# Vision tower on eight cores: clock-keeping products removed, class-row product split, first affine folded into a copy, last gates moved

### What is the reference?

```python
h = L0_tok_ref(log_dt, inv_A_real, A_imag, B_ri, x, 256)     # (32, 256, 256)
h = concatenate([broadcast(cls_tok), h], axis=1)
h = h + attn(layernorm(h))   # xn = ln_w * norm(x) + ln_b; q, k, v = xn @ Wq, Wkv; 16 heads of 64;
                             # rmsnorm of q and k; softmax(q k^T) v; @ Wo
h = h + ffn(layernorm(h))    # s = x @ Win + bin; g = sum_i relu(s * W1_i + b1_i) * W2_i + b2, i < 16; g @ Wout + bout
```

### Which lines change?

- `direction(1)`, one of the two products of class directions, moves from the preamble's end to behind the barrier.
- The class row's output product (`wo`, 8 products) is issued in two halves: one behind the first image's transposes, one behind attention slot 0 with the small `scc` product. Its readers follow at attention slot 2 and 3.
- For the first image the transposes take the normalised tokens without the affine; the affine is applied per partition in VectorE's copy out of PSUM (two instructions instead of one). GpSimd's affine of the untransposed tokens is done at front slot 7; its only reader left is the `xb` job of the class row.
- Front jobs of the first image: `kt0` goes ahead of `v00`, `kt1` and `k10` one slot later. In later images the first half of the keys is scaled at front slot 3 instead of 2.
- 13 of the 16 gates of image 2 go to slots 16 to 19, which are walked behind the last image's slots, or spread thinner.
- All `keep_clock` products are removed.

```diff
-    def tensor(self, pe):
+    def tensor(self, pe, part):
...
+        half = PAIRS // 2
+        if part == 0:
+            self.direction(1)
+        if part == 1:
+
+            pe.wait_ge(self.directions_ready, 1)
+            for c in range(LC):
...
+            last.then_inc(self.turned, 1)
+        if part in (1, 2):
+            for c in range((part - 1) * half, part * half):
+                last = mm(psum[7][0:HEADS, 0:DIM], blocks[:, 3, c, :], wt.wo[:, c, :], start=(c == 0), stop=(c == PAIRS - 1))
+        if part == 2:
+            for c in range(PAIRS):
+                last = mm(psum[7][0:HEADS, DIM:DIM + 1], blocks[:, 2, c, :], self.ones[:, :], start=(c == 0),
+                          stop=(c == PAIRS - 1))
+            last.then_inc(self.class_done, 1)
...
             cls.direction(0)
-            cls.direction(1)
...
-               ("u", 1, "dve"), ("rs0", 1, "dve"), ("v00", 1, "dve"), ("kt0", 2, "dve"), ("v01", 3, "dve"),
-               ("kt1", 3, "dve"), ("k10", 4, "act"), ("k11", 5, "act"), ("qt2", 6, "dve"), ("qt3", 6, "dve"),
+               ("u", 1, "dve"), ("rs0", 1, "dve"), ("kt0", 2, "dve"), ("v00", 2, "dve"), ("v01", 3, "dve"),
+               ("kt1", 4, "dve"), ("k10", 5, "act"), ("k11", 5, "act"), ("qt2", 6, "dve"), ("qt3", 6, "dve"),
...
-SCALE_SLOTS = [(1, 7)] + [(2, 10)] * (BATCHES - 1)
+SCALE_SLOTS = [(1, 7)] + [(3, 10)] * (BATCHES - 1)
...
+FIRST_AFFINE_SLOT = 7
+CLASS_SLOTS = {0: 2, 2: 3}
...
-    {13: range(0, 5), 14: range(5, 10), 15: range(10, MI)}, {10: range(0, MI)}]
+    {13: (0,), 14: (1,), 15: (2,), 16: range(3, 7), 17: range(7, 10), 18: range(10, 13), 19: range(13, MI)}, {10: range(0, MI)}]
...
-SPARE_XT, SPARE_SCORES, SPARE_Z2, SPARE_LAST = 5, 5, [2] * (BATCHES - 1) + [3], 12
...
-        order += [("back", BATCHES - 2, HEADS + slot), ("back", BATCHES - 1, slot), ("gates", BATCHES - 1, slot),
+        order += [("back", BATCHES - 2, HEADS + slot), ("back", BATCHES - 1, slot),
+                  ("gates", BATCHES - 2, HEADS + slot), ("gates", BATCHES - 1, slot),
...
-            def keep_clock(bank, n):
-
-                for _ in range(n):
-                    mm(bank[:, :], wt.w16[0][:, 0, 0:P], wt.w16[0][:, 0, 0:512], start=True, stop=True)
-
...
-                    wait(pe, s["xn_ready"], b, 1, 1)
+                    if b.add:
+                        wait(pe, s["xn_ready"], b, 1, 1)
+                    else:
+                        wait(pe, s["z_ready"], b, TT, TT)
...
-                    ins = nc.vector.tensor_copy(xnt[:, :, :].rearrange("p c t -> p (c t)"), bank[:, :])
-                    fs.did(ins)
+                    if b.add:
+                        fs.did(nc.vector.tensor_copy(xnt[:, :, :].rearrange("p c t -> p (c t)"), bank[:, :]))
+                    else:
+
+                        for c in range(LC):
+                            fs.did(ts(xnt[:, c, :], bank[:, c * SEQ:(c + 1) * SEQ], ln_w[:, c:c + 1], ln_b[:, c:c + 1],
+                                      ALU.mult, ALU.add))
```

More of the change, by code:

```diff
@@ L182, in direction @@
         last.then_inc(self.directions_done, 1)
-    def tensor(self, pe):
+    def tensor(self, pe, part):
         mm, psum, wt, blocks = self.nc.tensor.matmul, self.psum, self.wt, self.blocks
[L186 to L206, removed]
-        copy, psum, wt = self.nc.vector.tensor_copy, self.psum, self.wt
[L208 to L215, removed]
@@ L217, in wait_copied @@
-    def wait_copied(self, eng):
-        eng.wait_ge(self.copied, 3)
+        half = PAIRS // 2
[4 more added lines that the diff above has]
+            for c in range(LC):
+                for which in range(2):
+                    lo = (2 * c + which) * HEADS
+                    last = self.nc.tensor.transpose(psum[1][:, lo:lo + HEADS], self.directions[:, which, c * P:(c + 1) * P],
+                                                    wt.ident[0:HEADS, 0:HEADS])
+            last.then_inc(self.turned, 1)
@@ new lines, in tensor, with scalar @@
+        if part in (1, 2):
[6 more added lines that the diff above has]
+            last.then_inc(self.class_done, 1)
+    def scalar(self, act, part):
+        if part == 3:
+            act.wait_ge(self.class_done, 1)
+            self.nc.scalar.activation(self.wt.wo[:, :, :], self.wt.wo[:, :, :], ACT.Copy,
+                                      scale=self.wt.unscale[:, 1:2]).then_inc(self.wo_scaled, 1)
@@ new lines, in vector @@
+    def vector(self, dve, part):
+        copy, psum, wt = self.nc.vector.tensor_copy, self.psum, self.wt
+        if part == 0:
+            dve.wait_ge(self.directions_done, 2)
+            copy(self.directions[:, :, :].rearrange("p a n -> p (a n)"), psum[7][0:HEADS, :]).then_inc(self.directions_ready, 1)
+        if part == 1:
+            dve.wait_ge(self.turned, 1)
+            copy(wt.w[:, :, UC:UC + 2 * HEADS],
+                 psum[1][:, 0:2 * LC * HEADS].rearrange("p (c n) -> p c n", c=LC)).then_inc(self.copied, 1)
+        if part == 3:
+            dve.wait_ge(self.class_done, 1)
+            copy(wt.z[:, :], psum[7][0:HEADS, 0:DIM]).then_inc(self.copied, 1)
+            copy(wt.scc[:, :], psum[7][0:HEADS, DIM:DIM + 1]).then_inc(self.copied, 1)
@@ L222, in preamble_program, with wait_copied @@
+    def wait_copied(self, eng, n):
+        eng.wait_ge(self.copied, n)
 def preamble_program(nc, psum, wt, ins, tokens, cls):
@@ L970, in schedule @@
         order.append(("front", 0, slot))
+        if slot == FIRST_SLOT:
+            order.append(("class", 0, 1))
     for b in range(BATCHES):
@@ L973, in schedule @@
             order.append(("attention", b, slot))
+            if b == 0 and slot in CLASS_SLOTS:
+                order.append(("class", 0, CLASS_SLOTS[slot]))
             if b == BATCHES - 1:
@@ L1290, in images @@
             work = {"attention": attention, "front": front_work, "back": back_work, "pre": pre_work, "gates": gates,
-                    "rows": lambda b, slot: rows(eng, slot), "class": lambda b, slot: directions(eng)}
+                    "rows": lambda b, slot: rows(eng, slot), "class": lambda b, part: directions(eng, part)}
             for kind, image, slot in ORDER:
@@ L1341, in pre_work, with affine @@
                     half_power(rstd[:, :], mv[:, :, 1], s["rstd_ready"])
-                if slot == AFFINE_SLOT:
+                if slot == AFFINE_SLOT and b.add:
                     wait(pool, s["z_ready"], b, TT, TT)
[L1345 to L1349, removed]
+                    affine(b)
+            def affine(b):
+                wn, bnn = (t[:, :].unsqueeze(1).to_broadcast([P, TT, DIM]) for t in (wt.ln_w, wt.ln_b))
+                xv = xn[b.parity][:, :, :]
+                step.did(pool.tensor_tensor(xv, xv, wn, ALU.mult))
+                step.settle()
+                pool.tensor_tensor(xv, xv, bnn, ALU.add).then_inc(s["xn_ready"], 1)
             def root(b, half, which, dst, ready):
@@ L1361, in front_work @@
             def front_work(b, slot):
+                if b.add == 0 and slot == FIRST_AFFINE_SLOT:
+                    front.wait_ready(pool, b, "xt")
+                    affine(b)
                 for half in range(2 if b.add < BATCHES else 0):
@@ L1390, in _ @@
             mm, tr = nc.tensor.matmul, nc.tensor.transpose
-            def keep_clock(bank, n):
-                for _ in range(n):
-                    mm(bank[:, :], wt.w16[0][:, 0, 0:P], wt.w16[0][:, 0, 0:512], start=True, stop=True)
             def scores(b, h):
                 par, pair = b.parity, h // 2
-                if b.add == 0 and h == 0:
-                    keep_clock(psum[4], SPARE_SCORES)
                 if h % 4 == 0:
@@ L1471, in front_job @@
                     if name == "k00":
-                        if b.add == 0:
-                            keep_clock(psum[4], SPARE_XT)
                         front.wait_copied(pe, b, "xt")
@@ L1480, in front_job @@
                 elif name == "u":
-                    cls.wait_copied(pe)
+                    cls.wait_copied(pe, 1)
                     for t in range(TT):
@@ L1525, in front_job @@
                     front.wait_copied(pe, b, "pc")
+                    wait(pe, s["xn_ready"], own, 1, 1)
                     for c in range(LC):
@@ L1568, in back_job @@
                     j = int(name[2])
+                    if b.add == 0 and j == 0:
+                        cls.wait_copied(pe, 3)
                     if b.add == BATCHES - 1 and j == 0:
@@ L1585, in back_job @@
                 elif name == "z2t":
-                    keep_clock(bank, SPARE_Z2[b.add])
                     wait(pe, s["z2_ready"], b, 1, 1)
@@ L1600, in back_job @@
                 elif name == "y":
-                    if b.add == BATCHES - 1:
-                        keep_clock(bank, SPARE_LAST)
                     wait(pe, s["gates_ready"], b, 1, 1)
@@ L1737, in _ @@
             at = Steps(dve, s["attn_step"])
+            ln_w, ln_b = (wt.cols[:, COL[n]:COL[n] + LC] for n in ("ln_w", "ln_b"))
```

### What does the profiler show before the change?

One profiled execution on the slowest core, in us unless ns is written; L12 is line 12 of the kernel. 1 busy time (PEld: TensorE's weight loads), 2 busy tenths in 40 slices (PEclk: granted clock), 3 DMA queues, 4 the chain that ended last, 5 costly groups with the idle time before them and its releaser, 6 DMA issues.

```text
span 366.7 us, 8680 instructions; the slowest of 8 cores (362.7 to 366.7 us)
## 1 busy us (share of the span) xinstructions
PE 306.2 (84%) x3189; PEld 225.9 (62%) x3189; DVE 290.0 (79%) x868; ACT 238.8 (65%) x618; POOL 129.1 (35%) x114
## 2 busy tenths in 40 slices
PE   2795479798995899789999878979997999969965
PEld 1795374364663677567677556757775777845632
DVE  6799986644969878987796899798789997876376
ACT  4796462243956878866666888775699885585114
POOL 6599980352290340740343074033305300100020
PEclk9999999997989999999999999999999999988988
DMA  7991022630000000000000000000000000000000
GB/s 174 327 335 59 2 75 73 60 28 1 2 0 2 4 0 2 2 0 4 2 0 2 3 3 0 2 3 29 2 3 1 2 2 3 31 0 2 0 29 30
DMA packets 9105, 11.86 MB, mean 32 GB/s; under 512 B 4820, under 2 KB 7128, under 8 KB 8936
## 3 DMA queue, kind: packets, MB, share of 16 engines
q1 hardware_dynamic: 8920, 11.28, 11.4%
q10 hardware_dynamic: 144, 0.03, 0.0%
HBM read 9.21 MB, written 2.10 MB: 31 GB/s over the span
## 4 chain that ended last, share of the span: by engine, by line
PE 47%; DVE 21%; ACT 8%; issue 5%; POOL 1%; DVEq 0%; ACTq 0%
PE bank L1478 9%; PE bank L1549 6%; PE bank L1439 5%; PE bank L1424 5%; DVE i_pt L1771 4%; DVE i_scaled L1756 4%; PE bank L1501 4%; PE bank L1410 4%; PE bank L1492 3%; DVE i_g L1985 2%; ACT i_pt L1640 2%; PE bank L1122 1%; ACT i_e L1624 1%; DVE i_ss L1909 1%; PE bank L1577 1%
## 5 line engine op out<-in xcount | busy, mean ns | idle before, releaser
L1624 ACT ACTIVATE i_e<-bank,i_nb,i_rq 128x256 f32<-128x256 f32 x128 | 71.3, 569 | 3.7 <-DVE i_scaled L1756 3.6
L1756 DVE TENSOR_SCALAR_CACHE_REDUCE i_scaled<-bank,i_nrq,i_nru 128x256 f32<-128x256 f32 x128 | 64.2, 539 | 1.4 <-PE bank L1410 1.2
L1640 ACT ACTIVATE i_pt<-bank 128x512 f16<-128x512 f32 x64 | 38.6, 604 | 28.6 <-PE bank L1424 28.6
L1771 DVE TENSOR_TENSOR i_pt<-bank,i_pt 128x512 f16<-128x512 f32 x64 | 43.9, 686 | 14.5 <-ACT i_pt L1640 14.5
L1478 PE MATMUL bank<-k_w,i_xnt 128*128 128x512 f16 x192 | 48.9, 394 | 6.6 <-DVE i_xnt L1846 5.3
L1358 POOL TENSOR_TENSOR i_rk<-i_ss,k_half 128x16 f32<-128x16 f32 x8 | 23.3, 2907 | 78.6 <-DVE i_ss L1914 78.6
L1439 PE MATMUL bank<-i_v,i_pt 128*128 128x64 f16 x768 | 33.9, 195 | 20.3 <-DVE i_pt L1771 20.2
L1439 PEld LDWEIGHTS bank<-i_v,i_pt 128*128 128x128 f16 x768 | 27.5, 99 | 35.3 <-DVE i_pt L1771 28.7
L1424 PE MATMUL bank<-k_consts,i_e 128*128 128x128 f32 x256 | 41.0, 283 | 0.0
L1478 PEld LDWEIGHTS bank<-k_w,i_xnt 128*128 128x128 f16 x192 | 18.6, 103 | 26.0 <-ACT i_ce L1688 5.0
L1358 POOL TENSOR_TENSOR i_rq<-i_ss,k_half 128x16 f32<-128x16 f32 x8 | 23.3, 2917 | 28.8 <-DVE i_ss L1858 28.8
(11 more groups left out here) (277 smaller groups left out, 658.8 us busy)
## 6 DMA issues: line engine op xcount, KB each, us to landing
k_w<-wkv SPq DMA_DIRECT2D x2, 1024.0 KB, 12.8
d_w_t<-wqk_t SPq DMA_DIRECT2D x1, 2048.0 KB, 20.4
k_w<-wq SPq DMA_DIRECT2D x1, 1024.0 KB, 9.0
k_wo<-wo SPq DMA_DIRECT2D x1, 1024.0 KB, 23.4
tokens<-turning SPq DMA_DIRECT2D x4, 256.0 KB, 2.1
out<-x_all SPq DMA_DIRECT2D x4, 256.0 KB, 2.1
x_all<-tokens SPq DMA_DIRECT2D x16, 48.0 KB
t_ct<-x SPq DMA_DIRECT2D x1, 512.0 KB, 6.0
```

The source lines that it names most:

```text
L1624: run(e[h % EXP_BUFS][:, t, :], score_bank(b, h)[:, t * SEQ:(t + 1) * SEQ], ACT.Exp, scale=rq[b.parity][:, t, h:h + 1], bias=nb[:, t, h:h ...
L1640: run(pt[h % 2][:, 0, :, :].rearrange("p k q -> p (k q)"), psum[TURN_BANK][:, :], ACT.Copy).then_inc(s["phi_ready"], 1)
L1756: ts(scaled[t][:, :], score_bank(b, h)[:, t * SEQ:(t + 1) * SEQ], nrq[:, t, h:h + 1], nru[:, t, h:h + 1], ALU.mult, ALU.min, accum_out=nb[ ...
L1771: tt(lo, psum[TURN_BANK][:, :], hi, ALU.subtract).then_inc(s["pt_copied"], 1)
```

### What were the times without the change?

| | |
|---|---|
| median of 3 runs | 369.88 us |
| profiled execution: its time | 368.49 us |
| profiled execution: span of the slowest core | 366.7 us |
| spans of the 8 cores | 362.7 to 366.7 us |
| mean granted TensorE clock of the cores | 0.967 to 0.981 |
| TensorE matmul busy | 306.2 us (84%) |
| VectorE busy | 290.0 us (79%) |
| ScalarE busy | 238.8 us (65%) |
| GpSimd busy | 129.1 us (35%) |
| chain that ended last, by engine | PE 47%, DVE 21%, ACT 8%, issue 5%, POOL 1% |

### What was predicted before the run?

The prediction took the path around the first image to be bound by a chain of short steps, not a full engine. Its terms, 1.8 + 2.6 + 1.5 - 1.5 + 3.0 - 1.5 + 0.5 = 6.4 us saved, gave 363.5 us, between 359.5 and 368.5.

### Did it help?

Change in run time: -1.1%.

The changed kernel takes 365.89 us (median of 4 runs, 364.54 to 389.27) against 369.44 us for the kernel before on the same chip: a ratio of 0.9891, 95% interval 0.9845 to 0.9938, so about 4.0 us faster. The profiled execution took 364.54 us with a span of 362.7 us on its slowest core.

The account below looks back on a forecast made before the run.

Parts of the forecast that it names:

- Barrier: Preamble's end: with one class direction behind the barrier, VectorE's first statistics wait less for TensorE; chain starts about 1.8 us earlier.
- Affine out of the path: First image, between VectorE's normalise and the transposes: GpSimd's affine becomes scale and bias in VectorE's copy; about 2.6 us saved.
- First scores: First image: transposed keys go ahead of a 2.72 us value product, five clock products (2.34 us) vanish; 1.5 us counted.
- Class-row work and the postponed affine: First image's crowded first slots: half the class row's output product, the later GpSimd affine and a lower clock cost 1.5 us.
- The gates: Near the end: thirteen of image 2's sixteen go behind the last scores; 3 us saved, 1.5 us given back in the tail.
- The steady images: Images after the first: each loses two short keeper products, about 0.5 us saved in all.
- The rival: First image without keepers: TensorE at half clock, some 9 us of work doubles, 372 us; chance of any slower time 0.11.

### Why was the prediction right in its direction, and where its terms missed?

The forecast was 363.5 us, between 359.5 and 368.5; measured were 365.89 us. The direction held, the gain was 4.0 us instead of 6.4 us, and it did not come from where most of it was forecast. The first image was counted at 4.4 us in all and gave nothing: both kernels reach score pair 6 (pairs of heads, 32 in all) about 127.6 us from their start. The last image's last slots and the steady images gave more than was forecast, and it is partly luck that this brought the time back into the range.

The main cause of the measured gain is the move of 13 of image 2's 16 gates behind the last scores: made alone in the kernel before, it gave a ratio of 0.9922 (0.9895 to 0.9948), that is about 2.9 of the 4.0 us, and cut the stretch from the last score pair to the last values from 20.2 to 16.3 us, exactly as the whole change does. The rest, about 1 us, is smaller than the intervals, and no run settles where it comes from. The stretches below are medians over the cores; up to pair 6, differences of about 1 us between them can be chance.

- **Barrier, 1.8 us forecast** (one of two products of class directions moved behind the barrier). It measured 1.5 us, on a wrong basis. The row that gave both directions 3.83 us held 17 of their 32 instructions; both take 7.1 us, the moved one 3.6. Most of that did not come through: VectorE's first statistics now wait for the tokens' DMA. Kernels with the old preamble had their first statistics at 63.5, 63.9 and 64.8 us, kernels with the new one at 62.0 to 63.3, so the 1.5 us are rough.
- **Affine out of the path, 2.6 us forecast.** 2.3 us came from the first statistics to the first key product; the scaled copy costs 0.99 us, the plain one cost 0.69. On five of the eight cores the moved direction is still running on TensorE when the normalised image is ready, and the stretch is 0.1 to 0.7 us longer there than the 5.90 us of the other three.
- **First scores, 1.5 us forecast.** 1.7 us. But with the gates alone moved, where the code up to here is the old one, this stretch took 13.9 us in place of 15.0, so about 1 us of it can be chance.
- **Class-row work and the postponed affine, 1.5 us charged.** This is the step that failed: 4.2 us were lost between score pairs 0 and 2, 1.6 us between pairs 3 and 5. The second half of the class row's output product (eight instructions, 1.9 to 2.4 us) and 0.5 us of small ones stand ahead of the value product that the exponentials wait for, and ScalarE's 2.0 us scaling of the output weights, which the sum did not name, stands ahead of the squares of the next keys, in a stretch where ScalarE has no gap. With the scaling alone moved four slots later, pairs 0 to 2 took 1.1 us less; with the product, VectorE's copies and the scaling all moved to slots 5 and 6, 3.6 us less, but 2.7 us came back between pairs 2 and 3. A lower clock, which the charge had named, is a part on five of the eight cores: the first scores take 1.46 us there and 0.83 us on the other three, and pairs 0 to 2 14.4 to 14.8 us against 13.7. With GpSimd's affine moved into its idle time, pairs 3 to 5 took 1.3 us less, which is that loss nearly whole; with the scaling moved as well it came back, as the scaling had been hidden in the wait that the affine made. The charge was low for two reasons: the same partial row sized the product at half its length, and work that cost nothing in a wait was charged little in slots where TensorE and ScalarE follow each other without slack.
- **The gates, 3 us forecast and 1.5 us given back.** 3.9 us in the last slots: TensorE's wait for probabilities is 1.69 us in place of 3.22, and the work behind it, the class row's products above all, runs at full clock (1.89 us in place of 3.58); from the start of that wait to the end of these products it is 4.5 us in place of 8.5. The tail lost 1.6 us, for two reasons that the runs separate: the gates alone lengthen it by 0.5 us, leaving the keepers out by 1.4 us.
- **The steady images, 0.5 us forecast.** 1.5 us, of which the removed keepers, the forecast's cause, give 0.2 net: with the keepers alone left out, pairs 6 to 29 took 179.43 us in place of 179.66, 0.31 us less between pairs 13 and 14 and 0.06 us more between pairs 21 and 22. Steps of 0.35 us between pairs 20 and 21 and of 0.91 us between pairs 25 and 26 appear with neither the gates nor the keepers alone. What makes them was not isolated; the keys' scaling one slot later, the edit left that reaches these images, was not run alone.
- **The rival: half clock through the first image, 372 us.** The time came up when the keepers alone were left out, 372.56 us, but by other sums: the first key products ran at half clock on most cores and cost 2.0 us up to pair 0, the tail another 1.4, where the rival had 9 us of work double. In the changed kernel the first half of the class row's product takes the keepers' place: it runs for 1.9 us right ahead of the first key products, and these take 2.76 us on all eight cores; without keepers and without it they take 5.30 us on five cores and 2.76 to 4.39 us on three. Whether this product or the shorter idle wait behind it (at most 0.1 us in place of 2.1) holds the clock was not run apart.

The chain of the end shows the price of an unkept tail. The kernel before and the kernel after, both core 0, timeline of TensorE's last products:

```profile
357.20 4.49 PE L1395 MATMUL bank<-k_w 128*128 128x512 f16 x12
362.18 1.13 PE L1607 MATMUL bank<-k_w_out,i_g 128*128 128x256 f32 x4 [0.49 <-DVE i_g L1991]
```

```profile
347.44 1.11 PE L1610 MATMUL bank<-k_consts,x_all 128*128 128x128 f32 x4 [1.13 <-DVE i_carrier L1983]
...
357.06 2.07 PE L1624 MATMUL bank<-k_w_out,i_g 128*128 128x256 f32 x4 [4.89 <-DVE i_g L2014]
```

The last product takes 0.94 us more, and nothing is left to hide it. It stands behind an idle wait of 4.89 us; the stretch from 352 to 363 us has a granted clock of 0.50, the lower of the two levels, 1.2 GHz. The Trainium skill's "TensorE: Matmul & The Clock Gate", Part 1, What's actually happening, has the clock set by how busy the engine has recently been; the trace agrees, with 2.07 us behind the idle wait against 1.13 us behind twelve keepers.

### What carries over to other kernels?

Work that is free in a wait is not free one stage later: ask of each moved piece which engine it lands on, what stands behind it in that engine's order, and whether that engine has a gap there, for readers of the moved result as well as for the product itself. A gap can be another delay's shadow: ScalarE's gap of 1.85 us that hid the scaling was gone once GpSimd's affine no longer delayed the keys. Clock-keeping products could go here where useful work filled the same wait; left out without that, they made the kernel 3.4 us slower. Before a row's duration goes into a sum, its instruction count should be compared with the code's.

### What did the runs show of the hardware?

A VectorE instruction of two SBUF inputs can take three times its length beside GpSimd. Between score pairs 25 and 26, the place of the 0.91 us step, one gate instruction on core 0 took 1.00 us before, started while GpSimd scaled keys (two instructions from 280.24 us, 2.05 us in all), and its counterpart 0.35 us after:

```profile
281.44 1.00 DVE L1985 SCALAR_TENSOR_TENSOR i_g<-turning,k_cols,i_g 128x128 f32<-128x128 f32 x1
```

```profile
278.98 0.35 DVE L2008 SCALAR_TENSOR_TENSOR i_g<-turning,k_cols,i_g 128x128 f32<-128x128 f32 x1
```

The counterpart started beside GpSimd's scaling as well, 0.84 us into the first of its two instructions (278.14 to 279.18 us), and took its usual time; the stalled one started 0.20 us into the second:

```profile
281.24 1.05 POOL L1334 TENSOR_TENSOR i_ks<-i_ks,i_rk 128x512 f32<-128x512 f32 x1
```

So overlap alone does not predict the stall; what is left of the GpSimd instruction does. Both VectorE instructions ended 0.15 us after the GpSimd instruction during which they started. So did, within 0.01 us, all 168 of these gate instructions that started during a scaling of keys or an affine in seven of the profiled kernels, all cores: those that started 0.2 us into it took 1.0 us, those 0.7 us into the affine's 1.3 us took 0.72, and those that started 0.2 us before its end lost nothing. The Trainium skill's "SBUF — State Buffer", SBUF: two separate sides, describes a port pair that such a VectorE instruction and a GpSimd instruction reading SBUF hold against each other for a whole instruction. The 1.00 us and the common end agree with that. No run here varied the overlap alone.
